# Layers of attention, mixture and experts on one core: the second count reads the score tile that is copied, and the front, the layer-0 attention and the experts get PSUM banks and SBUF of their own

## The chip, the cores and the metric

The kernel runs on one core of one Trainium2 chip. The metric is the device time in microseconds (us) of one launch, the median of several runs. The work is eight batches of 512 tokens with 128 features, all computed by the one core.

## What is computed

The reference, cut to its four stages (each with a layer norm in front of it):

```python
x = x + L0_attn(layernorm(x))   # 16 heads; q = [x Wq | x Wr], k = [x Wk | x Wr] per head (8 + 32 wide), softmax over 512 keys
x = x + L0_ffn(layernorm(x))    # one mixing matrix per batch: the top 2 of 8 low-rank experts, gated by token 0
x = x + L1_attn(layernorm(x))   # 8 heads; thr = the 51st largest score of each row, softmax over scores >= thr;
                                # then a gated mix of the result and of a "distilled" one
x = x + L1_ffn(layernorm(x))    # top-2 routing per token to 8 experts of 688 hidden units, 128 places each, gelu(x w0) * (x w1) wo
```

The costly parts are the layer-0 scores (64 tiles of 128x512 per batch, computed twice: once for the row maxima, once transposed for the exponent), the search for the 51st largest of 512 scores in 32 tiles of 128 rows, and the experts.

## The kernel before

Each batch `b` goes through five stages, each a Python generator per engine, whose every `yield` ends a step: `proj` (layer norm, layer-0 projections, their high and low half-precision parts written to DRAM and read back as the stacked tiles `k0s` and `q0s`), `attend` (layer-0 attention), `after` (output projection, layer-0 mixture, layer-1 projections, the variance of the scores), `mid` (the search for the threshold, layer-1 attention, routing, dispatch) and `experts`.

`in_order` runs them as a software pipeline, by an order written out per engine in `ORDER`. The table is passed once per period. The token `h1*3` means: three steps of `attend` for the batch that is one behind the newest. So one period holds the end of `mid` of the batch three behind (`m3`), `attend` of the batch one behind (`h1`), the search in `mid` of the batch two behind (`m2`), `proj` of the newest (`p0`), `experts` of the batch three behind (`e3`), `after` of the batch one behind (`f1`), and the first steps of `attend` of the newest (`h0`). An engine carries out its steps strictly in this order, so a step that waits holds up everything behind it.

The places that the change touches:

- **The search** (`mid`, L858 on TensorE, L1137 and L1147 on ScalarE, L1426 to L1446 on VectorE). A first trial threshold comes from the variance. For each of 32 tiles TensorE computes the scores (`score_rows`), ScalarE counts how many lie above the trial (a Sign with an accumulated sum, `count` with r = 0). Groups of eight tiles then get a second trial (`next`). Then there are two more passes of TensorE over all tiles: one is copied to SBUF (`rank`, `ranked`, four buffers), and VectorE takes row maximum, mask, eight largest, replace, eight largest from it; one is counted against the second trial (`count` with r = 1). That is 96 score tiles per batch.
- **Banks.** PSUM has eight banks of 128x512 f32. Layer-0 scores and maxima rotate over banks 0, 1, 2; bank 3 holds the layer-0 weighted sums; `proj` and `after` use banks 2 and 3; the search uses 4 and 5, layer-1 attention 4 to 7, the experts 0 and 1. In `steps0` a maximum tile (L763, reduced at L1296) and a score tile (L775, exponent at L1070) alternate, after a lead of `LEAD` = 19 maxima.
- **SBUF.** `front_arena` holds `q0s`, `k0s`, the probabilities, and in the same places the half-precision parts of `proj` (`dense0`) and the work of `after` (`full1`, `dense1`). Therefore the loads of `q0s` (L544 and L547, queued on SyncE) wait until `after` of the batch before has computed its variance (`var_psum`), and `attend` of a batch starts only after that load. The loads of `k0s` are issued earlier, in the middle of the experts.
- **Expert weights** stream through three slots (`STREAM` = 3); four DMAs per expert (L522) are issued when the expert three before has been computed (`ye_psum`).

Of the kernel before, what the change touches and what calls it, by code (L numbers as in the profile page):

```python
# [49 lines left out]
STREAM = 3  # L50
# [11 lines left out]
        "h1 f2 h1*3 e3 p0*2 e3*2 p0 e3*3 f1 e3 p0*2 e3*2 m2"),  # L62
# [10 lines left out]
    "ACT": (  # L73
# [6 lines left out]
    "DVE": (  # L80
# [33 lines left out]
def attention_steps(heads, maxima):  # L114
# [35 lines left out]
def rank_steps():  # L150


    def counts(r, g):

        return [("count", r, i) for i in range(g * GRP, (g + 1) * GRP)] + [("next", r, g)] * (r == 0)

    out, rest = [("first", 0, 0)] + counts(0, 0), []
    for r in range(2):
        for g in range(1 - r, TI // GRP):
            rest += counts(r, g)  # L160
    per = -(-len(rest) // (TI // 2))
    for i in range(0, TI, 2):
        out.append(("rank", 0, i))
        out += rest[:per]
        rest = rest[per:]
    return out
# [17 lines left out]
def two_layers(nc, a, out):  # L184
# [3 lines left out]
    with ExitStack() as ctx:  # L188
# [135 lines left out]
        dense1 = front_arena[:, 0:1536].bitcast(BF16).rearrange("p (w i t) -> p w i t", w=2, t=S)  # L324
        full1 = front_arena[:, 1536:2560].rearrange("p (w t) -> p w t", w=2)
        rest1 = front_arena[:, 2560:3584].rearrange("p (w t) -> p w t", w=2)
        ktok = front_arena[:, 3584:3840].bitcast(BF16).rearrange("p (t d) -> p t d", t=NT)
        gram = front_arena[:, 3840:3904].bitcast(BF16)
        qgram = front_arena[:, 2560:2816].bitcast(BF16)
# [91 lines left out]
        count_tile = signal("count_tile", 2 * TI)  # L421
# [36 lines left out]
        stream = [signal(f"stream_{n}") for n in range(STREAM)]  # L458
# [18 lines left out]
        def _(sp):  # L477
# [36 lines left out]
            def load_expert(n):  # L514
                e, slot = n % E1, n % STREAM
                ready = stream[slot]
                for dst, src in (
                        (w0[:, slot, 0:FH], a["L1_ffn_w0_kernel"][e]), (w1[:, slot, 0:FH], a["L1_ffn_w1_kernel"][e]),
# [5 lines left out]
            def proj(b):  # L524
# [1173 lines left out]
```

## Time and profile before

| | |
|---|---|
| median of 3 runs | 2363.93 us (2360.43 to 2365.91) |
| the profiled execution | 2365.86 us, of which 2364.1 us are the profiled span |
| VectorE busy | 1877.4 us, 79% |
| TensorE busy (matmul) | 1754.3 us, 74% |
| ScalarE busy | 1222.6 us, 52% |
| GpSimd busy | 115.8 us, 5% |
| mean granted TensorE clock | 0.827 |

The profile's page gives the busy time of each engine and its costliest groups of instructions by line. The trace behind it can be asked for the busy time in any stretch, for what each engine waited for, and for the instructions in order of time. Times in a trace are counted from the start of the span. A wait is shown as the engine's idle time in front of an instruction, with the instruction or DMA that ended it. A matmul's end is modelled, so TensorE's busy share is an upper one.

The last instruction of a batch on VectorE is the addition at L1650. In this execution it starts at about 680, 946, 1213, 1475, 1740, 1998, 2216 and 2361 us, which cuts the span into periods.

### The profile page before, as it was taken

Reading aid. Unit: us, or ns where it says so; the run is one execution under the profiler, and the core shown is the slowest. Engines: PE = TensorE matmul, PEld = TensorE weight load, DVE = VectorE, ACT = ScalarE, POOL = GpSimd, SP = SyncE. Lnnn points to the kernel's source line nnn. Section 1 sums busy time; section 2 is a strip of 40 time slices with the busy share of each in tenths; the row PEclk is TensorE's granted clock in tenths of the full one; section 3 lists DMA queues with packets and bytes.
Section 4 is the critical chain, followed back from the end, with each engine's and each line's share of the span. In section 5 each row is a group of like instructions: output and inputs, shape, how many; then the busy total and the mean of one; then the engine's idle time right before and its main releaser. Section 6 shows DMA issues by size and latency. Waiting matters only on the chain. (4 is left out here: it accounts for less than half of the span.)

```text
span 2364.1 us, 27232 instructions
## 1 busy us (share of the span) xinstructions
PE 1754.3 (74%) x8288; PEld 826.3 (35%) x8288; DVE 1877.4 (79%) x4281; ACT 1222.6 (52%) x2609; POOL 115.8 (5%) x146
## 2 busy tenths in 40 slices
PE   2564774878778787878778787878778786767658
PEld 1121121122642246222642256223643255215327
DVE  1535799799887988799887989899987988598662
ACT  1240773467625674467625673467625673466222
POOL 0001000100010000100010000100000000000000
PEclk8695885888879897897878898988877887768779
DMA  5424114010652036110552046100642022202103
GB/s 105 79 50 72 18 33 75 13 20 1 150 111 28 1 106 136 28 20 1 150 111 28 1 110 149 22 9 9 171 77 28 1 72 92 27 1 90 60 0 95
DMA packets 145924, 138.77 MB, mean 59 GB/s; under 512 B 13207, under 2 KB 129255, under 8 KB 145767
## 3 DMA queue, kind: packets, MB, share of 16 engines
q1 hardware_dynamic: 145774, 136.99, 27.0%
q8 instruction: 68, 1.11, 0.2%
q14 instruction: 82, 0.67, 0.1%
HBM read 115.39 MB, written 21.04 MB: 58 GB/s over the span
## 5 line engine op out<-in xcount | busy, mean ns | idle before, releaser
L1296 DVE TENSOR_REDUCE mx<-PS 128x1 f32<-128x512 f32 x512 | 337.3, 682 | 109.8 <-PE PS L763 107.7
L858 PE MATMUL PS<-back_arena 96*128 96x512 bf16 x768 | 318.5, 451 | 141.8 <-ACT back_arena L1137 94.9
L1137 ACT ACTIVATE back_arena<-PS,ntrial 128x512 bf16<-128x512 f32 x512 | 350.6, 696 | 95.3 <-PE PS L858 53.4
L1070 ACT ACTIVATE front_arena<-PS 128x512 f32<-128x512 f32 x512 | 290.9, 616 | 142.3 <-PE PS L775 139.1
L763 PE MATMUL PS<-front_arena 120*128 120x512 f16 x512 | 232.7, 467 | 84.6 <-DMA front_arena<-parts 57.2
L1157 ACT ACTIVATE back_arena<-PS 128x512 f32<-128x512 f32 x256 | 149.1, 597 | 274.6 <-PE PS L922 273.7
L1015 PE MATMUL PS<-xeT,w 128*128 128x128 f32 x1536 | 226.0, 301 | 30.0 <-DVE late_arena L1646 22.8
L775 PE MATMUL PS<-front_arena 121*128 121x512 f16 x512 | 206.7, 429 | 42.5 <-DVE mx L1296 25.2
L1545 DVE SCALAR_TENSOR_TENSOR back_arena<-PS,back_arena 128x512 f32<-128x512 f32 x256 | 167.6, 687 | 84.2 <-ACT back_arena L1157 83.5
L1015 PEld LDWEIGHTS PS<-xeT,w 128*128 128x128 f32 x1536 | 210.2, 212 | 53.6 <-DVE late_arena L1646 25.9
L858 PEld LDWEIGHTS PS<-back_arena 96*128 96x128 bf16 x768 | 75.7, 104 | 380.7 <-ACT back_arena L1137 204.0
L1432 DVE SCALAR_TENSOR_TENSOR back_arena<-back_arena,trial 128x512 f32<-128x512 f32 x256 | 181.9, 743 | 0.0
L1147 ACT ACTIVATE back_arena<-PS 128x512 f32<-128x512 f32 x256 | 145.9, 609 | 63.0 <-issue 29.6
L1442 DVE MATCH_REPLACE8 back_arena<-back_arena 128x512 f32<-128x512 f32 x256 | 171.3, 675 | 0.0
L1438 DVE MAX8 back_arena<-back_arena 128x8 f32<-128x512 f32 x256 | 167.0, 682 | 0.0
L1446 DVE MAX8 back_arena<-back_arena 128x8 f32<-128x512 f32 x256 | 166.0, 681 | 0.0
L785 PE MATMUL PS<-front_arena,vaug 128*32 128x512 f32 x1024 | 160.7, 704 | 0.6
L1426 DVE TENSOR_REDUCE rowmax<-back_arena 128x2 f32<-128x1024 f32 x128 | 154.6, 1208 | 0.6
L992 PE MATMUL PS<-wo,late_arena 128*128 128x128 f32 (+1 forms) x768 | 126.3, 313 | 24.8 <-DVE late_arena L1646 24.8
L922 PE MATMUL PS<-back_arena 99*128 99x512 bf16 x256 | 110.0, 429 | 32.5 <-DVE back_arena L1545 16.8
L992 PEld LDWEIGHTS PS<-wo,late_arena 128*128 128x128 f32 (+1 forms) x768 | 113.0, 216 | 45.7 <-issue 32.8
L763 PEld LDWEIGHTS PS<-front_arena 120*128 120x128 f16 x512 | 52.6, 104 | 196.2 <-issue 93.8
(236 smaller groups left out, 2269.4 us busy)
## 6 DMA issues: line engine op xcount, KB each, us to landing
w<-in_L_ffn_w_kernel SPq DMA_DIRECT2D x128, 344.0 KB, 3.6
front_arena<-parts SPq DMA_DIRECT2D x48, 512.0 KB
wo<-in_L_ffn_wo_kernel SPq DMA_DIRECT2D x64, 320.0 KB, 4.1
parts<-front_arena SPq DMA_DIRECT2D x24, 768.0 KB, 5.3
back_arena<-parts SPq DMA_DIRECT2D x96, 128.0 KB, 6.3
front_arena<-parts SPq DMA_DIRECT2D x48, 128.0 KB
xin<-in_L_attn_x SPq DMA_DIRECT2D x8, 256.0 KB, 15.9
out<-xres SPq DMA_DIRECT2D x8, 256.0 KB, 3.6
```

Source lines behind the costliest of these rows:

```text
L763: pe.matmul(bank(to[0]), q0s[0:K0, h, qt * 128:(qt + 1) * 128], k0s[0:K0, h, :], start=True, stop=True).then_inc(tile_ready.sem, tile_read ...
L775: pe.matmul(bank(to[0]), k0s[0:K0 + 1, h, kt * 128:(kt + 1) * 128], q0s[0:K0 + 1, h, :], start=True, stop=True).then_inc(score0.sem, score ...
L858: return pe.matmul(bank(to), q1s[0:K1, h, qt * 128:(qt + 1) * 128], k1s[0:K1, h, :], start=True, stop=True)
L992: mm = pe.matmul(PS[:, 0, HALF:HALF + D], hid[0:n, e % 2, c, :], wo[0:n, (E1 * b + e) % STREAM, c, :], start=(c == 0), stop=(c == FC - 1))
L1015: mm = pe.matmul(PS[:, to, c * 128:(c + 1) * 128], weights[:, slot, cc:cc + 128], xeT[:, e * CAP:(e + 1) * CAP], start=True, stop=True)
L1070: act.activation(probs0[:, w % RING, :], bank(to[0]), ACT.Exp, scale=SCALE0).then_inc(prob0.sem, prob0.one())
L1137: act.activation(junk[:, n % 2, :], bank(4 + seen % 2), ACT.Sign, bias=ntrial[:, r, i:i + 1], accum_out=signs[:, r, i:i + 1]).then_inc(cou ...
L1296: dve.tensor_reduce(mx0[:, g:g + 1], bank(to[0]), AX.X, ALU.max).then_inc(tile_maxed.sem, tile_maxed.one())
L1432: dve.scalar_tensor_tensor(work[:, j % 2, :], ranked[:, j % 4, :], trial[:, 1, j:j + 1], ranked[:, j % 4, :], ALU.is_le, ALU.mult).then_in ...
L1438: used(j, dve.max(below[:, j, 0:8], work[:, j % 2, :]))
L1442: used(j, dve.match_replace(work[:, j % 2, :], below[:, j, 0:8], work[:, j % 2, :], -3.0e38))
L1545: dve.scalar_tensor_tensor(p, bank(4 + to[1]), 0.0, p, ALU.is_ge, ALU.mult).then_inc(prob1.sem, prob1.one())
```

## The change

1. **The second count.** The separate pass of 32 score tiles for `count` with r = 1 is gone. ScalarE reads each `rank` tile twice in a row: it copies it to `ranked`, then counts it against the second trial. So a `rank` tile now waits for the second trial of its group, and its bank is freed by the count. VectorE's work in the search is unchanged.
2. **Banks.** Layer-0 scores and maxima rotate over banks 0 and 1 only, the weighted sums use bank 2, `proj` and `after` share bank 3, and the experts use 6 and 7. Every projection now waits for the one before to be read. `wk1` and `wq1` become two steps.
3. **SBUF.** `dense0` and the work of `after` move to a new `front_work`. `k0s` and `q0s` are loaded together, as soon as all layer-0 scores of the batch before are computed (`score0`). `attend` of the next batch no longer waits for the variance.
4. **Expert weights.** Two slots in place of three, with `w0` and `w1` (`up_loaded`, freed by `gate_up`) apart from `wo` (`down_loaded`, freed by `ye_psum`).
5. **The order** of all engines is a new one.
6. The DMA scratch of the compiler object is set to 8192.

```diff
-STREAM = 3
+STREAM = 2
 ORDER = {
     "SP": (
-        "h1 f2 h1*3 e3 p0*2 e3*2 p0 e3*3 f1 e3 p0*2 e3*2 m2"),
+        "h1 f2 p0*2 h1*3 p0 e3*17 p0 m2 f1"),
     "PE": (
...
-        "h1*7 m2 h1*3 m2*2 h1*6 m2 h1*6 m2 h1*5 m2*2 h1*3 m2*2 h1*2 m2*3 p0 e3*2 p0*2 e3 m2*2 p0 e3 p0 m2 e3 "
-        "p0*2 e3 m2 p0 e3 f1 e3 f1 e3 m2*3 e3 m2 e3 m2 f1 e3 m2*2 f1 m2*2 f1 m2 e3 m2*2 e3 m2 e3 m2 f1 e3 f1 "
-        "e3 f1*2 m2*2 e3 m2*3 f1 m2 e3 m2*2 e3 m2 e3 f1 e3*2 f1*2 e3*3 m2 h0*3 m2 h0*2 m2 h0*8 m2*3 h0"),
+        "h1*5 m2*2 h1*2 m2 h1 m2 h1*2 f1 m2 f1 e3 f1 e3 f1 e3 m2 e3 h0*3 e3*3 m2 e3*4 m2 e3*13 h0*2 f1 m2 f1 "
+        "m2 f1 h0 m2 f1*4 m2*5 f1 m2 h0 m2*2 f1 m2*4 f1 h0 m2*2"),
...
     "DVE": (
...
+        "m2 h1 m2*2 h1 m2 h1 m2*2 h1 m2*2 h1 m2*3 h1 m2 h1 m2 h1 m2*2 h1 m2*2 h1 m2*2 h1 m2 h1 m2 h1 m2*19 h1 "
+        "m2*22 h1 m2*8 f1 m2 e3 f1 e3 m2*2 f1 m2 e3 f1 m2*3 e3 m2*3 e3 m2*6 e3 m2*2 e3 m2*2 e3 m2*5 e3 m2*3 "
...
-        out[n] = (*step, [(filled + i) % 3 for i in range(fill)])
+        out[n] = (*step, [(filled + i) % (2 if maxima else 3) for i in range(fill)])
...
-        dense0 = front_arena[:, 8192:11264].bitcast(F16).rearrange("p (w i t) -> p w i t", w=2, t=S)
+        front_work = sb("front_work", [128, 3904])
+        dense0 = front_work[:, 0:3072].bitcast(F16).rearrange("p (w i t) -> p w i t", w=2, t=S)
...
@@ sync: proj
                 sp.wait_ge(parts0_out.sem, parts0_out.at(b, 32))
+                if b:
+                    sp.wait_ge(score0.sem, score0.at(b, 0))
                 for dst, own, parts in ((k0s, 1, (0, 1, 0)), (q0s, 0, (0, 0, 1))):
-                    if own == 0:
-                        yield
-                        if b:
-                            sp.wait_ge(var_psum.sem, var_psum.at(b - 1, 1))
-                            sp.wait_ge(parts1_out.sem, parts1_out.at(b - 1, 16))
...
@@ sync: experts
                     if n + STREAM < B * E1:
+                        sp.wait_ge(gate_up.sem, gate_up.at(b, 2 * e + 2))
+                        load_up(n + STREAM)
+                    yield
+                    if n + STREAM < B * E1:
                         sp.wait_ge(ye_psum.sem, ye_psum.at(b, e + 1))
-                        load_expert(n + STREAM)
+                        load_down(n + STREAM)
...
@@ tensor: attend
                 yield
-                pe.wait_ge(lo0.sem, lo0.at(b, 2 + NT))
                 pe.wait_ge(v0_ready.sem, v0_ready.at(b, 1))
-                if b >= 1:
-                    pe.wait_ge(var1_ready.sem, var1_ready.at(b - 1, 1))
-                if b >= 3:
-                    pe.wait_ge(out_ready.sem, out_ready.at(b - 3, 1))
+                if b:
+                    attended(b - 1)
                 pe.wait_ge(stack0.sem, stack0.at(b + 1, 0))
...
@@ tensor: mid
-                        free[n % 2] = (counted, count_tile.count)
+                        free[n % 2] = (counted, count_tile.count + rank_tile.count)
...
-                            free[n % 2] = (rank_copied, rank_tile.count)
+                            free[n % 2] = (counted, count_tile.count + rank_tile.count)
...
@@ scalar: mid
+                def count(at, r, i):
+                    n = counted.count
+                    if n >= 2:
+                        act.wait_ge(counted.sem, n - 1)
+                    act.activation(junk[:, n % 2, :], bank(4 + at % 2), ACT.Sign, bias=ntrial[:, r, i:i + 1],
+                                   accum_out=signs[:, r, i:i + 1]).then_inc(counted.sem, counted.one())
...
                     elif what == "rank":
+                        act.wait_ge(trial_ready.sem, trial_ready.at(b, 2 + i // GRP))
...
                             act.activation(ranked[:, j % 4, :], bank(4 + seen % 2), ACT.Identity
                                            ).then_inc(rank_copied.sem, rank_copied.one())
+                            count(seen, 1, j)
```

## Rows read from the trace of the kernel before

**Rows 1.** The page: the span, and each engine's busy time, share and instructions.
```profile
span 2364.1 us, 27232 instructions
PE 1754.3 (74%) x8288; PEld 826.3 (35%) x8288; DVE 1877.4 (79%) x4281; ACT 1222.6 (52%) x2609; POOL 115.8 (5%) x146
```

**Rows 2.** Stretches: length, busy of PE, PEld, DVE, ACT, POOL, clock, DMA share, GB/s.
```profile
1213.00:1475.00 262.00, 209.96 (x1034) 101.91 (x1034) 232.41 (x535) 153.30 (x327) 14.09 (x14) 0.87 0.30 66
1740.00:1998.00 258.00, 207.92 (x1008) 100.55 (x1007) 225.26 (x512) 148.24 (x319) 11.39 (x9) 0.84 0.18 45
2216.00:2361.00 145.00, 102.02 (x577) 61.62 (x577) 63.65 (x172) 38.48 (x72) 1.01 (x1) 0.86 0.13 39
```

**Rows 3.** Waits of VectorE in 1213:1475: total us, times, longest.
```profile
DVE xres L1650 <- PE PS L1030: 7.2, 2, 3.8
DVE back_arena L1545 <- ACT back_arena L1157: 6.7, 9, 1.3
DVE mx L1296 <- PE PS L763: 3.3, 5, 1.1
DVE xres L1264 <- PE PS L710: 1.8, 3, 1.0
DVE late_arena L1646 <- ACT late_arena L1205: 1.7, 2, 1.2
DVE front_arena L1288 <- ACT front_arena L1050: 1.7, 2, 1.1
DVE small L1328 <- ACT small L1095: 1.4, 1, 1.4
```

**Rows 4.** The page's costliest groups: busy us, mean ns, idle before and its releaser.
```profile
L858 PE MATMUL PS<-back_arena 96*128 96x512 bf16 x768 | 318.5, 451 | 141.8 <-ACT back_arena L1137 94.9
L775 PE MATMUL PS<-front_arena 121*128 121x512 f16 x512 | 206.7, 429 | 42.5 <-DVE mx L1296 25.2
L1545 DVE SCALAR_TENSOR_TENSOR back_arena<-PS,back_arena 128x512 f32<-128x512 f32 x256 | 167.6, 687 | 84.2 <-ACT back_arena L1157 83.5
```

**Rows 5.** SyncE in order of time: the loads of k0s and q0s of batch 0, of q0s of batch 1, and 1192:1204.
```profile
43.53 0.34 SPq L544 DMA_DIRECT2D front_arena<-parts  x1
...
202.10 0.30 SPq L544 DMA_DIRECT2D front_arena<-parts  x1
...
1192.87 0.37 SPq L544 DMA_DIRECT2D front_arena<-parts  x1
...
1202.48 0.83 SPq L522 DMA_DIRECT2D w<-in_L_ffn_w_kernel  x2
```

**Rows 6.** TensorE in order of time: its first layer-0 tiles of batches 0 and 1.
```profile
74.98 1.44 PE L763 MATMUL PS<-front_arena 120*128 120x512 f16 x3 [36.71 <-DMA front_arena<-parts]
...
218.59 2.58 PE L763 MATMUL PS<-front_arena 120*128 120x512 f16 x5 [16.53 <-DMA front_arena<-parts]
```

**Rows 7.** The expert loads issued in 1202:1205, to landing; stretches, as in rows 2.
```profile
DMA to landing us min/median/max: 11.0/11.6/12.4
91.00:150.00 59.00, 50.04 (x244) 13.04 (x243) 32.81 (x53) 37.41 (x70) 0.00 (x0) 0.97 0.00 1
```

**Rows 8.** ScalarE in order of time: exponents, and two counts in a row.
```profile
1094.78 1.57 ACT L1070 ACTIVATE front_arena<-PS 128x512 f32<-128x512 f32 x3
...
1407.59 0.68 ACT L1137 ACTIVATE back_arena<-PS,ntrial 128x512 bf16<-128x512 f32 x1
...
1408.25 0.69 ACT L1137 ACTIVATE back_arena<-PS,ntrial 128x512 bf16<-128x512 f32 x1
```

**Rows 9.** VectorE in order of time: the last pair of tiles of a search, and the batch's last addition.
```profile
1197.44 1.20 DVE L1426 TENSOR_REDUCE rowmax<-back_arena 128x2 f32<-128x1024 f32 x1
1198.56 0.55 DVE L1646 TENSOR_TENSOR late_arena<-PS,late_arena 128x384 f32<-128x384 f32 x1
...
1204.33 0.69 DVE L1472 TENSOR_TENSOR back_arena<-back_arena,trial 128x512 f32<-128x512 f32 x1 [0.20 <-DVE back_arena L1446]
...
1212.46 0.69 DVE L1650 TENSOR_TENSOR xres<-PS,xres 128x512 f32<-128x512 f32 x1 [3.44 <-PE PS L1030]
```

More of the change, by code:

```diff
@@ L150, in rank_steps, with counts @@
 def rank_steps():
[L153 to L161, printed above, removed]
+    def counts(g):
+        return [("count", 0, i) for i in range(g * GRP, (g + 1) * GRP)] + [("next", 0, g)]
+    out, rest = [("first", 0, 0)] + counts(0), []
+    for g in range(1, TI // GRP):
+        rest += counts(g)
     for i in range(0, TI, 2):
         out.append(("rank", 0, i))
-        out += rest[:per]
-        rest = rest[per:]
+        out += rest[:3]
+        rest = rest[3:]
     return out
@@ L797, in after @@
                     pe.wait_ge(v0_ready.sem, v0_ready.at(b + 1, 1))
-                turn(otok[0], o_turned[0], 2)
+                turn(otok[0], o_turned[0], 3)
                 yield
@@ L804, in after @@
                 pe.wait_ge(xn_ready[0].sem, xn_ready[0].at(b, 1))
-                turn(xn[0], xnT_psum[0], 2)
+                turn(xn[0], xnT_psum[0], 3)
                 yield
@@ L816, in after @@
                 pe.wait_ge(xn_ready[0].sem, xn_ready[0].at(b, 2))
-                turn(xn[0], xnT_psum[0], 2)
+                turn(xn[0], xnT_psum[0], 3)
                 yield
@@ L820, in after @@
                 pe.matmul(bank(3), wk1[:], xnT[0][:], start=True, stop=True).then_inc(proj1.sem, proj1.one())
-                pe.matmul(bank(2), wq1[:], xnT[0][:], start=True, stop=True).then_inc(proj1.sem, proj1.one())
                 yield
                 pe.wait_ge(full1_ready.sem, full1_ready.at(b, 1))
+                pe.matmul(bank(3), wq1[:], xnT[0][:], start=True, stop=True).then_inc(proj1.sem, proj1.one())
+                yield
+                pe.wait_ge(full1_ready.sem, full1_ready.at(b, 2))
                 by_tokens(3, xnT[0], wv1[:], proj1)
@@ L1006, in experts @@
                     if u % 2 == 0:
-                        pe.wait_ge(stream[slot].sem, 64 * ((E1 * b + e) // STREAM + 1))
-                    for weights, freed, ready, to in ((w0, gelu_ready, up_psum, 0), (w1, hid_ready, gate_up, 1)):
+                        pe.wait_ge(up_loaded[slot].sem, 32 * ((E1 * b + e) // STREAM + 1))
+                    for weights, freed, ready, to in ((w0, gelu_ready, up_psum, 6), (w1, hid_ready, gate_up, 7)):
                         if u >= 1:
                             pe.wait_ge(freed.sem, freed.at(b, u))
-                        if to == 0 and u % 2 == 1 and e >= 1:
+                        if to == 6 and u % 2 == 1 and e >= 1:
                             pe.wait_ge(ye_ready.sem, ye_ready.at(b, e))
@@ L1048, in proj @@
                     yield
+                    if b >= 2 and i == 0:
+                        act.wait_ge(parts1_out.sem, parts1_out.at(b - 1, 0))
                     act.wait_ge(proj0.sem, proj0.at(b, i + 1))
-                    act.activation(dense0[:, 0, i, :], bank(2 + i % 2), ACT.Identity, bias=bias0[:, i:i + 1]
+                    act.activation(dense0[:, 0, i, :], bank(3), ACT.Identity, bias=bias0[:, i:i + 1]
                                    ).then_inc(hi0.sem, hi0.one())
@@ L1077, in attend @@
                             act.wait_ge(av_turned[0].sem, av_turned[0].at(b, g))
-                        act.activation(avs[0][:], bank(3), ACT.Identity
+                        if b and g == 0:
+                            act.wait_ge(y_psum[0].sem, y_psum[0].at(b - 1, 1))
+                        act.activation(avs[0][:], bank(2), ACT.Identity
                                        ).then_inc(av_copied[0].sem, av_copied[0].one())
@@ L1101, in after @@
                     yield
+                    if w and b < B - 1:
+                        act.wait_ge(parts0_out.sem, parts0_out.at(b + 2, 0))
                     act.wait_ge(proj1.sem, proj1.at(b, 2 - w))
-                    act.activation(full1[:, w, :], bank(2 + w), ACT.Identity, bias=bias1[:, w:w + 1]
+                    act.activation(full1[:, w, :], bank(3), ACT.Identity, bias=bias1[:, w:w + 1]
                                    ).then_inc(full1_ready.sem, full1_ready.one())
@@ L1299, in attend @@
                         yield
+                        if b and g == 0:
+                            dve.wait_ge(o_turned[0].sem, o_turned[0].at(b, 0))
                         normalise(0, b, g, DH0, to[0])
@@ L1316, in after @@
                 dve.wait_ge(gate_psum.sem, gate_psum.at(b, 1))
-                step(dve.tensor_copy(small[:, 0:8], PS[:, 2, 0:E0]))
+                step(dve.tensor_copy(small[:, 0:8], PS[:, 3, 0:E0]))
                 step(dve.max(gate_val[:], small[:, 0:8]))
@@ L1379, in after @@
                     dve.wait_ge(gcol_ready.sem, gcol_ready.at(b, 0))
[L1380 to L1381 removed]
+                step(dve.tensor_scalar(gcol_front[:], PS[:, 3, 256:257], bgp1[:, 0:1], None, ALU.add))
+                dve.tensor_tensor(gram[:], PS[:, 3, 0:128], head_block[:], ALU.mult
                                   ).then_inc(gram_ready.sem, gram_ready.one())
@@ L1454, in mid @@
                 for what, r, i in steps_rank:
-                    if what == "count":
-                        done += 1
+                    done += {"count": 1, "rank": 2}.get(what, 0)
                     if what == "first":
```

117 lines of the change are left out of this document (61 added, 56 removed), and 32 rows, old and new, of the table ORDER.

## The prediction

> **What bounds the kernel now.** I read the busy times first [rows 1]. VectorE is the busiest engine with 79%, TensorE follows with 74%, ScalarE has 52%. No engine is full, so I cut the span at the last addition of each batch and looked at single periods [rows 2]. From 1213 to 1475 us VectorE is busy for 232.4 of 262 us, TensorE for 210.0, ScalarE for 153.3. The full periods before and after look alike. The period from 1740 has no projection any more, the next one no layer-0 attention either, and the last one, 145 us, is the end of a single batch in which VectorE is busy for 63.7. So a full period is VectorE's work plus 29.6 us in which VectorE stands. That is all a change can take that leaves VectorE's instructions as they are, and this one does leave them: the search, the maxima, the layer-1 mask and the small steps are the same in number and shape.
>
> The waits of VectorE say where these 29.6 us lie [rows 3]. One half of the 7.2 us in front of L1650 belongs to the period before. That leaves 3.8 us for the experts' combination, 6.7 us for the layer-1 masks that wait for ScalarE's exponent, 3.3 us for maxima that wait for TensorE, and 6.6 us for the steps of proj, after and experts (1.8 + 1.7 + 1.7 + 1.4). The rest is in gaps of some tenths that every order has. None of the large waits names the search's counts.
>
> **Part 1, the second count.** It removes 32 of 96 search tiles per batch on TensorE, 32 x 0.451 = 14.4 us per period or 115 us in all [rows 4]. ScalarE loses nothing, for the 64 counts and the 32 copies stay. TensorE isn't the bound, so the 14.4 us are worth what waits they end. TensorE's search tiles are themselves released by ScalarE [rows 4], and VectorE's pairs of tiles stand without a gap in the search: a pair takes 6.9 us from 1197.44 to 1204.33 with an expert product of 0.55 us in it [rows 9]. I cost this part at nothing by itself. It adds one thing: VectorE's row maximum needs two copies, and now a count lies between them (0.66 us from one to the next [rows 8]). That shows only at the first pair, where ScalarE isn't ahead: +0.5 us per period.
>
> **Part 2, the order and the banks.** What the new order does to each wait of rows 3:
> - Layer-1 masks, 6.7 us. The gaps arise where several masks follow each other with no maximum between them: a mask takes 0.69 us [rows 4], the chain of two matmuls, exponent and mask about 1.1 us per tile. The new order spreads 13 maxima and the last steps of after over the 32 tiles. About ten tiles still stand bare, with some 2 us of other work among them, and 10 x 0.4 - 2 = 2 us stay: -4.8 us (bounds -6.7 and 0).
> - Maxima that wait for TensorE, 3.3 us, and the mixing step behind them. The six projections move here, so TensorE gets more to do, but VectorE gets their six low parts to fill with: -1.5 us (bounds -3.3 and +3).
> - Steps of proj, after and experts, 6.6 us. The projections leave the experts' stretch, and the gate's exponent comes after the last expert's, with 4 us of search and maxima in front of its reader: -3.6 us.
> - The combination, 3.8 us. From the last expert product at 1198.56 to the addition at 1212.46 are 13.9 us [rows 9]. In the new order VectorE has 3.6 us of search, two maxima, 1.4 us of search and 4 us of gating in that time, 10.5 us in all: 2.9 us stay, -0.9 us.
> - Layer-0 scores now have one bank in turn with the maxima. One score then needs a matmul (0.43 us [rows 4]), an exponent (0.5 to 0.6 [rows 8]) and two hand-overs, about 1.2 us, where it took 59/64 = 0.92 us when attention ran alone [rows 7]. In a full period VectorE does at least 1.4 us, mostly 3 us, of other work per score, so this is hidden. In the first period nothing hides it: 45 x 0.28 + 5 = +17 us there.
> - New waits: at the end of attention ScalarE has 18 exponents, 7 counts and three rank pairs in front of the last score. At 0.53 us (three take 1.57 [rows 8]), 0.66 and 2.4 us that makes 9.5 + 4.6 + 7.3 + 1.5 for the rest and 2 for gaps, 25 us behind the last maximum. VectorE's normalisation then waits 1 to 2 us and the residual 1 us. The second residual of after, now right behind the combination, waits 0.7 us for the mixing matmuls. Together +2.7 us.
>
> Sum without the loads: -10.8 + 0.5 + 2.7 = -7.6 us per period.
>
> **Part 3, the loads of k0s and q0s.** This is the dear term. All twelve DMAs are now issued at the last layer-0 score. For batch 0, with the queue empty, the first was issued at 43.53 and the first maximum tile ran at 74.98: 31.5 us; the six of q0s alone took from 202.10 to 218.59, 16.5 us [rows 5, 6]. They overlapped with the experts and the combination; k0s was loaded earlier. So in the new kernel they land 25 + 0.3 + 31.5 = 57 us after the last maximum. TensorE's order places the wait for them (h0*3) after the fourth half-expert, in front of the fifth. VectorE needs that fifth one after: six pairs and a half of the search (6.35 us each without the product) and a last row maximum, 41.5 us; two second trials and two normalisations, 2.6; residual with variance, standardising and gate steps of after, 5.7; four expert products, 2; waits, 2: 54 us. Behind the load, TensorE still does two maxima and the expert half, then ScalarE the gelu, 2 to 3 us. The weights of that expert are queued behind the load as well: such ones, issued at 1202.48, took 11.0 to 12.4 us to land behind q0s [rows 5, 7], so another 1 to 2 us. VectorE stands for 57 + 2.5 + 1.5 - 54 = 7 us; as ScalarE may be a little faster I take 6 (bounds 0, if the last score comes 7 us sooner, and 15, half of the load, if VectorE runs out of search tiles too, whose matmuls are behind the same wait).
>
> The Trainium skill, "DMA: Bandwidth & Descriptors", Specifications, gives 435 GB/s as the ceiling of the fabric and 512 B as the least size for line rate; the runs here are 1 KB. By it the 3.9 MB would take 9 us (an estimate from that page) and no stall would be left. The two loads in the trace went at a quarter of that, and the trace decides. It is the second rival.
>
> **Part 4, two weight slots.** No wait for weights is among VectorE's [rows 3], and beside the search an expert has time enough. Only at the very end, where the experts run alone, I allow +1 us (bounds 0 and 5). The DMA scratch changes nothing that these rows show.
>
> **The sum.** Five periods with projections: 5 x (-7.6 + 6) = -8. The period from 1740 has no load to wait for: -7.6. The first two: attention of batch 0 loses 17 us, but the next attention no longer waits for after (the 16.5 us in front of its first tile go [rows 6], and the load starts earlier), and after of batch 0 is then held by the same wait: -4 together. The last two: -1 for the combination, +1 for the slots, 0. Total about -20 on the profiled 2365.9 us, hence 2346; the median of the runs is 1.9 us below the profiled execution, hence **2344 us**.
>
> **The rivals.**
> - *The load is covered* (0.17). If the twelve DMAs land in under 24 us, or the last score comes sooner, the 6 us vanish in five periods: 2344 - 30 = 2314, and about 2305 if the layer-1 gaps close too. For it: the wait is placed where it must cost nothing if the load takes about 27 us. Against it: 31.5 us with an empty queue.
> - *The load is exposed and TensorE is stopped with it* (0.26): slower. The place is the wait in front of the fifth half-expert. If VectorE stands 15 us there, five periods give 5 x (15 - 7.6) = +37, and with -7.6, -4 and 0 for the others +25: 2389. It decides against the change from (5 x 7.6 + 7.6 + 4)/5 = 10 us on. For it: search, experts and after all lie behind that wait in TensorE's order. Against it: my count above.
> - *Nothing moves* (0.12): the change takes work from an engine that isn't the bound, and what the order wins it pays back at the load: 2364.
> - *The forecast* (0.45): 2344, by itself 2325 to 2358.
>
> **Range and chances.** The low end lies below the first rival, 2300; the high end above the second, 2400. A measurement of this kernel tells about 0.2% from no change. Faster by more: 0.43 of the forecast and the 0.17, 0.60. Within: 0.13, slower by more: 0.27.
>
> **What would show it.** TensorE's search group shrinks from 768 to 512 matmuls while VectorE's busy time stays near 1877 us. VectorE's waits in front of L1545's group fall to some 2 us per period. In front of the fifth expert product of a period stands a wait of 3 to 9 us, and TensorE's first layer-0 tile of a period is released by the DMA of the stacked tiles. The score stage of batch 0 takes 76 instead of 59 us. If no wait on that DMA shows and the time is above 2360, the mistake is in the gaps of part 2; if it stops VectorE for over 10 us, the second rival holds.

## The result and the profile after

The changed kernel takes 2446.78 us (median of four runs, 2443.7 to 2452.15), the kernel before beside it 2362.18 (2358.43 to 2365.91): a ratio of 1.036, interval [1.034, 1.038]. The prediction was 2344, faster; it is slower by 85 us, and outside the range of 2300 to 2400. The page of the changed kernel, with the rows that answer to [rows 1] and [rows 4]:

```profile
span 2441.7 us, 26558 instructions
...
PE 1741.1 (71%) x8032; PEld 797.0 (33%) x8032; DVE 1886.3 (77%) x4281; ACT 1171.2 (48%) x2585; POOL 118.7 (5%) x146
...
L1318 DVE TENSOR_REDUCE mx<-PS 128x1 f32<-128x512 f32 x512 | 347.2, 684 | 166.3 <-PE PS L767 164.1
...
L767 PE MATMUL PS<-front_arena 120*128 120x512 f16 x512 | 224.5, 452 | 185.0 <-DMA front_arena<-parts 91.1
L864 PE MATMUL PS<-back_arena 96*128 96x512 bf16 x512 | 225.8, 467 | 137.2 <-ACT back_arena L1139 130.7
...
L1568 DVE SCALAR_TENSOR_TENSOR back_arena<-PS,back_arena 128x512 f32<-128x512 f32 x256 | 168.1, 686 | 68.0 <-ACT back_arena L1177 67.2
...
L1669 DVE TENSOR_TENSOR late_arena<-PS,late_arena 128x384 f32<-128x384 f32 x128 | 71.0, 554 | 105.4 <-PE PS L1019 97.6
```

VectorE executes the same 4281 instructions. Its busy time is 9 us longer (1886.3 us, 1877.4 before), so of the 78 us of span 69 are time in which it stands. TensorE's search group has shrunk from 768 to 512 matmuls (L864), and the idle time in front of the layer-1 masks is less (L1568, 68.0 us; 84.2 before). But it has grown in front of the maxima (L1318, 166.3 us) and of the expert products (L1669, 105.4). In the kernel before these two were 109.8 and 57.2:

```profile
L1296 DVE TENSOR_REDUCE mx<-PS 128x1 f32<-128x512 f32 x512 | 337.3, 682 | 109.8 <-PE PS L763 107.7
...
L1646 DVE TENSOR_TENSOR late_arena<-PS,late_arena 128x384 f32<-128x384 f32 x128 | 70.6, 551 | 57.2 <-PE PS L1015 42.3 <-ACT late_arena L1205 14.4
```

By batch: the last addition starts at 680, 946, 1212, 1475, 1739, 1998, 2216 and 2361 us in the kernel before, at 714, 981, 1253, 1523, 1796, 2059, 2287 and 2438 in the changed one. So 34 us are lost up to the end of batch 0, then 1, 6, 7, 10, 3, 10 and 6. The first and the last two of these need a second look. Two stretches of the kernel before, then the same two of the changed one (length, busy of PE, PEld, DVE, ACT, POOL, clock, DMA share, GB/s):

```profile
0.00:680.00 680.00, 443.38 (x1890) 177.74 (x1890) 487.07 (x1083) 318.94 (x676) 38.90 (x74) 0.79 0.32 62
1998.00:2216.00 218.00, 150.24 (x679) 77.06 (x677) 168.88 (x377) 104.16 (x234) 8.10 (x6) 0.77 0.20 48
```

```profile
0.00:714.00 714.00, 443.20 (x1789) 169.75 (x1790) 477.10 (x1042) 306.39 (x666) 36.94 (x69) 0.82 0.30 57
2059.00:2287.00 228.00, 150.62 (x684) 76.81 (x682) 178.93 (x408) 104.27 (x240) 9.59 (x7) 0.74 0.20 50
```

Before the first addition VectorE now has 41 instructions and 10 us of work less (477.1 us, 487.1 before), so it stands 44 us longer there, not 34. The work comes back at the end: 10 us more in the last period but one (178.9, 168.9 before) and 5 in the last (68.4, 63.7 before). Of the 17 us that the last two periods lose, 15 are this moved work.

Further stretches of the changed kernel, the first the score stage of batch 0 to answer to the 59 us of [rows 7], the others to answer to [rows 2]:

```profile
105.00:191.00 86.00, 64.51 (x260) 16.59 (x264) 37.06 (x58) 42.48 (x76) 0.00 (x0) 0.96 0.06 19
...
1254.00:1523.00 269.00, 206.68 (x997) 97.28 (x997) 232.74 (x534) 145.05 (x323) 14.42 (x14) 0.86 0.30 64
...
1796.00:2059.00 263.00, 207.82 (x981) 94.42 (x980) 227.15 (x514) 141.50 (x315) 13.45 (x13) 0.82 0.17 43
...
2287.00:2438.00 151.00, 102.83 (x580) 62.44 (x579) 68.43 (x182) 38.39 (x72) 1.01 (x1) 0.83 0.14 45
```

In the full period VectorE's busy time is 232.7 us (232.4 before), and it stands 36.3 us instead of 29.6. VectorE's waits there (total us, times, longest), to answer to [rows 3]:

```profile
DVE late_arena L1669 <- PE PS L1019: 12.0, 7, 8.4
DVE mx L1318 <- PE PS L767: 9.0, 10, 1.6
DVE back_arena L1568 <- ACT back_arena L1177: 4.4, 6, 1.2
...
DVE xres L1284 <- PE PS L717: 1.1, 1, 1.1
...
DVE front_work L1310 <- ACT front_work L1056: 0.8, 1, 0.8
DVE late_arena L1669 <- ACT late_arena L1225: 0.7, 1, 0.7
...
DVE xres L1673 <- PE PS L1034: 0.4, 1, 0.4
```

The combination (L1673) stands 0.4 us where it stood 3.8, the masks 4.4 where they stood 6.7. Against that the maxima went from 3.3 to 9.0 us, and 12.0 us of waits for the experts' up matmuls (L1019, the products with `w0` and `w1`) are new; they were 0.3 before. The longest of these, 8.4 us, seen in order of time (start, duration, engine and line, and in brackets the idle time ahead with its releaser):

```profile
1440.14 0.33 SPq L546 DMA_DIRECT2D front_arena<-parts  x1
...
1453.94 3.00 SPq L549 DMA_DIRECT2D front_arena<-parts  x1
...
1460.27 0.84 SPq L518 DMA_DIRECT2D w<-in_L_ffn_w_kernel  x2
...
1472.94 1.01 PE L767 MATMUL PS<-front_arena 120*128 120x512 f16 x2 [5.84 <-DMA front_arena<-parts]
...
1475.39 2.93 PE L1019 MATMUL PS<-xeT,w 128*128 128x128 f32 x12 [1.45 <-DMA w<-in_L_ffn_w_kernel]
...
1478.43 0.56 DVE L1669 TENSOR_TENSOR late_arena<-PS,late_arena 128x384 f32<-128x384 f32 x1 [8.35 <-PE PS L1019]
```

The twelve DMAs of k0s and q0s are issued from 1440.14 on, TensorE's first tile from them runs at 1472.94, 32.8 us later, and then it still waits 1.45 us for expert weights issued behind them.

### The profile page after: what moved, and what is told of

The parts are those of the page before. It is cut to its first block and busy times, and to the rows that moved or that the text cites. A ratio compares the mean times of both kernels' runs of the same rounds, so it can differ in the third digit from the quotient of the medians.

```text
span 2441.7 us, 26558 instructions
## 1 busy us (share of the span) xinstructions
PE 1741.1 (71%) x8032; PEld 797.0 (33%) x8032; DVE 1886.3 (77%) x4281; ACT 1171.2 (48%) x2585; POOL 118.7 (5%) x146
## 5 line engine op out<-in xcount | busy, mean ns | idle before, releaser
L1318 DVE TENSOR_REDUCE mx<-PS 128x1 f32<-128x512 f32 x512 | 347.2, 684 | 166.3 <-PE PS L767 164.1
L1078 ACT ACTIVATE front_arena<-PS 128x512 f32<-128x512 f32 x512 | 304.2, 613 | 208.2 <-PE PS L779 207.1
L864 PE MATMUL PS<-back_arena 96*128 96x512 bf16 x512 | 225.8, 467 | 137.2 <-ACT back_arena L1139 130.7
L1019 PE MATMUL PS<-xeT,w 128*128 128x128 f32 x1536 | 225.7, 301 | 51.5 <-ACT ye L1215 26.4
L779 PE MATMUL PS<-front_arena 121*128 121x512 f16 x512 | 216.9, 429 | 40.7 <-ACT front_arena L1078 30.6
L1019 PEld LDWEIGHTS PS<-xeT,w 128*128 128x128 f32 x1536 | 203.5, 208 | 80.3 <-issue 50.8
L1177 ACT ACTIVATE back_arena<-PS 128x512 f32<-128x512 f32 x256 | 149.3, 596 | 155.0 <-PE PS L927 154.4
L1568 DVE SCALAR_TENSOR_TENSOR back_arena<-PS,back_arena 128x512 f32<-128x512 f32 x256 | 168.1, 686 | 68.0 <-ACT back_arena L1177 67.2
L1166 ACT ACTIVATE back_arena<-PS 128x512 f32<-128x512 f32 x256 | 155.5, 607 | 56.9 <-DVE back_arena L1456 48.4
L789 PE MATMUL PS<-front_arena,vaug 128*32 128x512 f32 x1024 | 176.0, 768 | 0.7
L1669 DVE TENSOR_TENSOR late_arena<-PS,late_arena 128x384 f32<-128x384 f32 x128 | 71.0, 554 | 105.4 <-PE PS L1019 97.6
L864 PEld LDWEIGHTS PS<-back_arena 96*128 96x128 bf16 x512 | 51.8, 103 | 306.2 <-ACT back_arena L1139 274.7
L1225 ACT ACTIVATE late_arena<-PS 128x384 f32<-128x384 f32 x128 | 63.0, 493 | 160.5 <-PE PS L1019 160.4
L779 PEld LDWEIGHTS PS<-front_arena 121*128 121x128 f16 x512 | 49.9, 99 | 275.5 <-ACT front_arena L1078 151.8
```

The lines of the kernel that those rows point to most:

```text
L779: pe.matmul(bank(to[0]), k0s[0:K0 + 1, h, kt * 128:(kt + 1) * 128], q0s[0:K0 + 1, h, :], start=True, stop=True).then_inc(score0.sem, score ...
L789: mm = pe.matmul(PS[32 * j:32 * j + 32, 2, :], vaug0[:, kt, 4 * g + j, :], probs0[:, (first + j) % RING, :], start=(kt == 0), stop=(kt == ...
L864: return pe.matmul(bank(to), q1s[0:K1, h, qt * 128:(qt + 1) * 128], k1s[0:K1, h, :], start=True, stop=True)
L1019: mm = pe.matmul(PS[:, to, c * 128:(c + 1) * 128], weights[:, slot, cc:cc + 128], xeT[:, e * CAP:(e + 1) * CAP], start=True, stop=True)
L1078: act.activation(probs0[:, w % RING, :], bank(to[0]), ACT.Exp, scale=SCALE0).then_inc(prob0.sem, prob0.one())
L1318: dve.tensor_reduce(mx0[:, g:g + 1], bank(to[0]), AX.X, ALU.max).then_inc(tile_maxed.sem, tile_maxed.one())
```

## The experiments

Ratios are to the kernel before, run in turns on the same chip. The theory when they began: the counts are free, the 34 us of the start come from the projections on one bank and the layer-0 scores on two, and the 6 to 10 us of a period from the load and from the two banks. The counts and the banks were tried each by itself first.

**count_alone.** The kernel before, with the second count on the shared tile and nothing else. Its own order would deadlock with it, so the first rank pair and counts 8 to 11 had to be moved behind the dispatch on TensorE and ScalarE.

```diff
-                            free[n % 2] = (rank_copied, rank_tile.count)
+                            free[n % 2] = (counted, count_tile.count + rank_tile.count)
...
+                        act.wait_ge(trial_ready.sem, trial_ready.at(b, 2 + i // GRP))
                         for j in (i, i + 1):
...
+                            count(seen, 1, j)
```

> The kernel before, with only the shared score tile: ScalarE copies a rank tile and counts it in a row, the 32 extra search matmuls per batch are gone, the old order stays (only the first pair and four counts are moved behind the dispatch, since the pair now needs the second trial). Theory (the part is worth nothing, TensorE isn't the bound): 2355 to 2370 us against 2362. Rival (copy and count in a row hold the row maximum or the score exponents, and this is what made the changed kernel slow): above 2385 us.

Measured 2458.46 us, ratio 1.043 [1.039, 1.048]. The prediction's "nothing by itself" doesn't hold under the old order. Of its page:

```profile
L1301 DVE TENSOR_REDUCE mx<-PS 128x1 f32<-128x512 f32 x512 | 337.9, 682 | 179.0 <-PE PS L761 177.2
...
L856 PE MATMUL PS<-back_arena 96*128 96x512 bf16 x512 | 225.1, 479 | 183.6 <-ACT back_arena L1125 180.4
```

TensorE does a third fewer search tiles, yet stands longer in front of them, 183.6 us, nearly all for ScalarE's counts (141.8 in [rows 4]), and what it issues next in its fixed order, the maxima's tiles, comes late to VectorE (L1301, 179.0 us). The granted clock was also lower in these runs (0.796 to 0.814; 0.825 to 0.839 in those of the kernel before beside them, whose run at 0.825 took 16 us more than that at 0.839). What part of the 100 us that is wasn't separated.

**before_moved.** To part the move from the tile: the kernel before, with all its three passes, and the moved steps alone. It ran after count_from_copy, whose 22 us its expectation names.

```diff
-h1*5 m2*4 m3 h1*3 m2 m3 h1*2 m3 h1*2 m3 m2*2 m3 h1*2 m2 m3 h1*2 m3 h1*3 m3 h1*3 m2
+h1*5 m2*4 m3 h1*3 m3 h1*2 m3 h1*2 m3*2 h1*2 m3 h1*2 m3 h1*3 m3 m2*4 h1*3 m2
```

> The kernel before, with its own three passes of score tiles, and with only those steps moved that the run with the shared tile under the old order had to move: the first rank pair and counts 8 to 11 behind the dispatch's transposes on TensorE and ScalarE. Theory M, that the move is what cost most of the 100 us there (freeing the bank by the copy had given back only 22): 2415 to 2445. Theory S, that the shared tile costs it by itself (two ScalarE operations of a pair back to back, the tiles of both passes bunched in TensorE's order): 2350 to 2375.

Measured 2385.34 us, ratio 1.010 [1.007, 1.013]. Neither number was met: the move costs 25 us, a quarter. The other 73 us of count_alone (79 by the ratios) come with the shared tile under this order.

**count_from_copy.** count_alone, with the pair copied before the wait for the second trial, the bank freed by the copy, and the counts reading the copy in SBUF.

```diff
-                            free[n % 2] = (counted, count_tile.count + rank_tile.count)
+                            free[n % 2] = (rank_copied, rank_tile.count)
...
+                        act.wait_ge(trial_ready.sem, trial_ready.at(b, 2 + i // GRP))
+                        act.wait_ge(rank_copied.sem, rank_copied.count)
+                        for j in (i, i + 1):
+                            count(ranked[:, j % 4, :], 1, j)
```

> The kernel before with the shared score tile alone (2458 us), but ScalarE copies a pair of score tiles without waiting for the second trial, the copy frees the bank, and the second count reads the copy in SBUF. No work of TensorE is added. Theory, that the 100 us were the bank held through copy and count and the copy's wait for the trial: back to 2350 to 2385. Rival, that they were the steps moved behind the dispatch in TensorE's and ScalarE's order: stays above 2430.

Measured 2435.82 us, ratio 1.034 [1.031, 1.037]. The number is the rival's, but its reason, the moved steps, accounts for only 25 us (before_moved). The held bank and the wait for the trial are 22 of the 73 us. The remaining 50 (56 by the ratios) aren't explained by it. That they come from two counts on ScalarE's path between a pair and the layer-0 work behind it, where the counts stood apart before, is argued only.

**after_from_copy.** The same edit in the changed kernel.

> The changed kernel with the same edit: the pair copied without waiting for the second trial, the bank freed by the copy, the second count from the copy. Theory, that the new order spaces the search's tiles so that the held bank costs little: 2435 to 2450, as the changed kernel. Rival, that the held bank costs here what it cost under the old order, in part: 2390 to 2430, with the search's matmuls waiting less for ScalarE's count.

Measured 2458.56 us, ratio 1.047 [1.042, 1.051], slower than the changed kernel's 1.036 and above both expectations. Freeing the bank sooner gains nothing under the new order and costs time, 12 us by the medians, 25 by the ratios. About half of the 12 lies in the last period but one, where VectorE waits 11.3 us for up matmuls instead of 5.9; why is open. So the bank held through copy and count isn't where the changed kernel loses its time. The changed kernel with three passes of its own was not tried; what the shared tile gives or costs in the new order stays open.

**first_batch_banks.** The changed kernel; in batch 0 alone the projections alternate between banks 2 and 3, and layer 0 rotates over banks 0, 1 and 4.

```diff
-                    if i >= 1:
-                        pe.wait_ge(lo0.sem, lo0.at(b, i))
-                    pe.matmul(bank(3), w, xnT[2][:]
+                    free_at = i - (b == 0)
+                    if free_at >= 1:
+                        pe.wait_ge(lo0.sem, lo0.at(b, free_at))
+                    pe.matmul(bank(proj_bank(b, i)), w, xnT[2][:]
```

> The changed kernel with batch 0 alone on more banks: its projections alternate over banks 2 and 3, its layer-0 maxima and scores rotate over banks 0, 1 and 4, as no other batch needs bank 4 yet. Order and all other batches are as in the changed kernel. Theory (the fewer banks made the start slow: first maximum tile at 88 instead of 75 us, score stage 86 instead of 59 us): 25 to 35 us less, 2412 to 2422 us. Rival (the start is late because after of batch 0 and attention of batch 1 wait for the load, whenever attention of batch 0 ends): the stage is shorter, but less than 12 us of it reach the end, above 2435 us.

Measured 2406.18 us, ratio 1.019 [1.015, 1.023]: 40 us back, more than the 34 of the start. The last addition of batch 0 comes at 680 again. TensorE's projections in the changed kernel, and then, of this run, its first layer-0 tiles and the score stage:

```profile
27.01 2.07 PE L746 MATMUL PS<-xnT,wq 128*128 128x512 f32 x2 [0.69 <-ACT xnT L1050]
30.73 2.04 PE L746 MATMUL PS<-xnT,wk 128*128 128x512 f32 x2 [1.66 <-DVE front_work L1310]
34.43 2.04 PE L746 MATMUL PS<-xnT,wr 128*128 128x512 f32 x2 [1.66 <-DVE front_work L1310]
```

```profile
75.92 5.57 PE L772 MATMUL PS<-front_arena 120*128 120x512 f16 x10 [36.76 <-DMA front_arena<-parts]
```

```profile
93.00:161.00 68.00, 56.11 (x260) 16.27 (x263) 35.37 (x57) 40.88 (x75) 0.00 (x0) 0.97 0.07 24
```

With one bank every projection waits 1.66 us for the low part of the one ahead, and the first layer-0 tile runs at 87.92 instead of 74.98 us [rows 6], 13 us later; with two banks it runs at 75.92. The score stage takes 86 us with two banks, 68 with three. It took 59 before [rows 7], but the new order also puts the six projections of batch 1 into it, so 18 us of the difference belong to the bank and 9 to the order.

**late_u0 and third_bank.** A third bank for layer 0 in every batch, from the 40th maximum on: bank 6, free between the dispatch and the experts. Expert 0's first up matmuls, which the changed kernel issues amid the scores, had to go behind layer 0's output matmul; late_u0 has that move alone, so the two differ by the bank (and the waits that guard it).

```diff
+            out[n] = (*step[:4], [6 if k == 2 else k for k in to])
...
-m3 h1*2 e3*2 h1*2 m2 ... f1 m2 f1 e3 f1
+m3 h1*4 m2 ... f1 m2 f1 e3*3 f1
```

> The changed kernel with a third bank for the layer-0 maxima and scores of every batch from the 40th maximum on: bank 6, which is free between the dispatch and the experts. For that the first half-expert is moved from there to just in front of the second. Theory (with two banks each maximum tile waits for the reduction of the one before, and VectorE then waits for the tile: 9.0 us of waits in front of the maxima in the period from 1254 against 3.3 before): 4 to 6 us less in each of seven periods, 2405 to 2420 us. Rival (TensorE's own order holds the tiles, and the banks don't matter): within 6 us of 2446.8.

> The changed kernel with one step of TensorE moved: expert 0's first up matmuls in front of its second, behind layer 0's output matmul, as the run with the third bank had it besides the bank. Theory, that the 55 us of that run came from the bank: 2440 to 2452, no change. Rival, that the moved matmuls gave part of it: below 2430.

Measured: third_bank 2391.59 us, ratio 1.016 [1.011, 1.020]; late_u0 2432.87, ratio 1.029 [1.026, 1.032]. third_bank is below both of its expectations. Of the 55 us (48 by the ratios) 14 to 16 belong to the moved matmuls (the rival of late_u0 was nearly right) and 32 to 41 to the bank. Two waits of VectorE and one of TensorE, first in late_u0 from 1250 to 1519, then in third_bank from 1213 to 1480:

```profile
DVE late_arena L1669 <- PE PS L1019: 9.3, 5, 6.5
DVE mx L1318 <- PE PS L767: 8.2, 11, 1.3
...
PE PS L767 <- DVE mx L1318: 7.0, 9, 1.7
```

```profile
DVE late_arena L1683 <- PE PS L1033: 11.3, 5, 8.4
DVE mx L1332 <- PE PS L779: 4.8, 8, 1.3
...
PE PS L779 <- DVE mx L1332: 2.1, 2, 1.7
```

With two banks TensorE waits 7.0 us for earlier reductions before it can fill a bank again, with three 2.1. VectorE's waits for the maxima's tiles fall from 8.2 to 4.8 us; they were 9.0 in the changed kernel. The load's stall, 8.4 at its longest, stays.

**third_first.** Both bank repairs.

> The changed kernel with both bank repairs at once: in every batch a third bank (6) for layer 0's scores from the 40th maximum on, and in batch 0 two banks in turn for the projections and three for layer 0 throughout. Theory, that both take away the same delay of the start (batch 0's last addition came at 688 with the one and at 680 with the other, at 714 in the changed kernel) and only the first acts in the periods: about 8 us off the run with the third bank, 2375 to 2388. Rival, that the two gains (55 and 40 us) are of different time and add: 2345 to 2358.

Measured 2377.1 us, ratio 1.009 [1.007, 1.012]: the two repair in part the same start, as the theory had it.

**late_h0.** The changed kernel; TensorE's wait for the load and the two maxima behind it go behind the combination.

```diff
-... f1 e3 m2 e3 h0*3 e3*3 m2 e3*4 m2 e3*13 h0*2 f1 ...
+... f1 e3 m2 e3*4 m2 e3*4 m2 e3*13 h0*5 f1 ...
```

> The changed kernel (2446.8 us) with one edit of the order: TensorE waits for k0s and q0s and does the next batch's first two maxima behind the experts' combination, not in front of the fifth half-expert; VectorE reduces these two behind its last addition. Theory P (only TensorE's wait in the middle of the experts holds VectorE, 8.35 us in the period from 1254): the wait goes, about 8 us in each of five periods, 2400 to 2415 us. Theory W (the weights of the fifth half-expert stand in the DMA queue behind the 12 loads and land 2.5 us after them): only 1 to 3 us per period go, 2430 to 2445 us.

Measured 2449.47 us, ratio 1.037 [1.032, 1.041]. No gain, above both theories, though the wait is no longer ahead of the half-expert:

```profile
1482.99 2.93 PE L1019 MATMUL PS<-xeT,w 128*128 128x128 f32 x12 [6.43 <-DMA w<-in_L_ffn_w_kernel]
1486.03 0.56 DVE L1669 TENSOR_TENSOR late_arena<-PS,late_arena 128x384 f32<-128x384 f32 x1 [6.49 <-PE PS L1019]
```

TensorE now waits 6.43 us for the weights themselves. The load holds VectorE through the weights that are queued behind it, wherever TensorE's own wait stands.

**short_load.** third_first; from batch 1 on each of the twelve DMAs moves one head of sixteen, so later batches work on batch 0's values in the other heads.

```diff
+                        hs = H0 if b == 0 else 1
-                        sp.dma_start(dst[DR * blk:DR * (blk + 1), :, :],
+                        sp.dma_start(dst[DR * blk:DR * (blk + 1), 0:hs, :],
```

> The changed kernel with both bank repairs (2377 us), and from batch 1 on each of the twelve DMAs of k0s and q0s moves one head of sixteen: the stack's other heads keep batch 0's values, so the output is wrong and the time shows what the burst costs. Theory, that the burst of 31 us holds up the experts' up weights and nothing else: the wait of 6.1 us in VectorE's experts stretch goes and each of six periods is 4 to 7 us shorter: 2335 to 2353, below the kernel before. Rival, that the weights' own loads through two slots are as late without it: 2368 to 2380.

Measured 2428.27 us, ratio 1.028 [1.025, 1.031], slower, against both. The total can't be used: the strange scores send some batches into the branch that redoes odd rows (8036 matmuls instead of 8032; three periods have a wait of 10 to 12 us for its result, and VectorE has 10 us more work in each). The first period has its full work and no such wait. First the stretch and VectorE's waits for the up matmuls in short_load, then both in third_first:

```profile
649.00:905.00 256.00, 198.59 (x1005) 93.47 (x1004) 233.28 (x535) 144.97 (x323) 14.44 (x14) 0.90 0.20 53
```

```profile
DVE late_arena L1689 <- PE PS L1039: 2.8, 4, 1.4
```

```profile
673.00:938.00 265.00, 206.48 (x1000) 97.71 (x999) 233.15 (x534) 144.82 (x323) 14.42 (x14) 0.86 0.29 65
```

```profile
DVE late_arena L1688 <- PE PS L1038: 7.8, 5, 5.0
```

The period is 9 us shorter, 5 of them in these waits. The rest is spread over small gaps, and the granted clock was also higher there (0.90 against 0.86), so 9 us is an upper bound for what the load costs a period.

**third_first_spread.** third_first with the wait of late_h0, and the twelve DMAs as six pairs, each ahead of one expert's up loads.

```diff
-h1 f2 p0*2 h1*3 p0 e3*17 p0 m2 f1
+h1 f2 p0*2 h1*3 p0 e3*2 p0 e3*2 p0 e3*2 p0 e3*2 p0 e3*2 p0 e3*7 p0 m2 f1
```

> The run before this one, with the twelve DMAs of k0s and q0s no longer in one burst: six pairs on SyncE's queue, each ahead of one expert's up weights, and TensorE's wait for them with the first two maxima behind the combination. Theory, that the stall of 8 us in the experts is the up weights standing behind the burst in the DMA engines: the stall goes and 5 to 8 us come off each of the six periods, 30 to 48 us in all, 2335 to 2350. Rival, that the late maxima then hold VectorE at the head of the next period instead: a stall of 6 us or more at the first maxima, and no change beyond 8 us from the run before.

Measured 2426.32 us, ratio 1.030 [1.027, 1.033]. In the period from 1232 to 1509:

```profile
DVE late_arena L1690 <- PE PS L1040: 19.4, 10, 3.9
```

The one stall of 5 to 6 us became ten small waits, 19.4 us together. The likely reason is argued, not shown: with two slots, weights can only be loaded when an expert is done, and now each set stands behind a pair. Late maxima, the rival's place, don't show.

**late_q0s.** The same with two halves: k0s where the burst was, q0s behind the loads that expert 5 frees, ahead of the next batch's first up loads.

```diff
-h1 f2 p0*2 h1*3 p0 e3*17 p0 m2 f1
+h1 f2 p0*2 h1*3 p0 e3*12 p0 e3*5 p0 m2 f1
```

> The changed kernel with both bank repairs, the burst in two: the six DMAs of k0s where they are, the six of q0s ahead of expert 6's up loads for the next batch, and TensorE's wait for them with the first two maxima behind the combination. Theory, that half the burst ahead of the weights delays them by about 15 us less, and the other half lands under the last experts: 2350 to 2368. Rival, that any DMA between the weights delays them (as in the run with six pairs, 2426): 2385 or more.

Measured 2355.03 us, ratio 0.998 [0.996, 0.999]. Its period from 1184 to 1446, and VectorE's largest waits for TensorE in it:

```profile
1184.00:1446.00 262.00, 204.69 (x1002) 96.28 (x1002) 233.49 (x534) 144.88 (x323) 14.42 (x14) 0.86 0.30 64
```

```profile
DVE mx L1339 <- PE PS L786: 5.8, 7, 1.5
DVE late_arena L1690 <- PE PS L1040: 2.8, 4, 1.4
DVE xres L1305 <- PE PS L731: 2.3, 2, 1.3
```

The waits for the up matmuls are at 2.8 us, as with the short load. Moving u0, the banks and the halved load (with the late wait, which alone gained nothing) take the ratio from 1.036 to 1.029, 1.009 and 0.998. The gain over the kernel before lies at the start: the last addition of batch 0 comes at 657 instead of 680 us, while the four full periods take 263 us each, where they took 265 on average. The last three periods take 20 us more than before; 16 of these are VectorE's busy time, as work has moved there in this order. This version holds the change's shared tile, its bank split for the experts and its two slots, and is level with the kernel before or a little faster; it is the fastest of all that ran.

## Why the prediction was wrong

**What bounds the kernel** held: VectorE's instructions stayed, and 69 of the 78 us of loss are VectorE standing.

**Part 2, "this is hidden"** was the first step that failed. The prediction priced two banks at +17 us in the first period, for the score stage alone, and at zero in a full period, because VectorE "does at least 1.4 us, mostly 3 us, of other work per score". In the full period the maxima stand 9.0 us instead of the 3.3 - 1.5 = 1.8 it arrived at, and a third bank takes them from 8.2 (late_u0) to 4.8. The count of other work was an average. It doesn't say whether that work lies where TensorE waits for a bank, and TensorE does wait: 7.0 us for reductions with two banks, 2.1 with three. In the first period the +17 was about right for what it priced: 86 against 68 us is 18 for the bank, and the stage's other 9 us come from the projections in it. But the 13 us for the six projections on one bank were not in the sum at all. They stand at the very start, where VectorE has nothing to fill them with, and the prediction looked at one bank for them in no sentence.

**Part 2, the other waits** were right in direction. The masks gave back 2.3 us (4.8 said), the combination 3.4 (0.9 said), the steps of proj, after and experts 6.6 - 1.1 - 0.8 - 0.7 = 4.0 (3.6 said). But the 7.6 us that part 2 and part 1 gave a period without the load never appear: with banks and load mended (late_q0s) a full period is 2 us shorter than before.

**Part 3** was near in size and half right in mechanism: 8.4 us of stall where 6 was taken, within its bounds; 32.8 us of load where 31.5 was. The prediction had TensorE's wait for the stack as the cause and the weights behind it as "another 1 to 2 us". late_h0 shows that they are two covers of one stall: with the first gone, the second is 6.4 us. The waits for up matmuls make 12.0 us in all; the 3.6 besides the stall were in no term. When the burst is cut or halved (short_load, late_q0s), 2.8 of such waits are left, so some 9 of the 12 go with the load. Why 2.8 are left, where 0.3 were before, is open.

**Part 1, "nothing by itself"**, is wrong under the old order, where the shared tile comes with 73 us; in the new order its price is open. The prediction read that ScalarE releases the search tiles, and looked at VectorE's gapless pairs in the search [rows 9], but not at what stands behind a search tile in TensorE's order, where 94.9 us of waiting for the counts [rows 4] were already the largest item.

**Part 4 and the last two periods**: 0 said, +17 measured, of which 15 are work of VectorE that has moved there from ahead of the first addition. The weight slots were not tried alone. In the last period VectorE waits 30.6 us for up matmuls in both kernels, so the +1 allowed there doesn't show.

**The sum** counted five periods with projections, and the fifth lies ahead of 680 us: the changed kernel has 11.9 us of waits for up matmuls there too. Against the forecast the profiled run came out this far off: up to the end of batch 0, -6 said (-4 and one period of -1.6) and +34 measured; the next four periods, -6 said and 1 + 6 + 7 + 10 = +24 measured; the period from 1739, -8 said and +3 measured; the last two, 0 said and +17 measured. The rival of the exposed load had the sign, but its point of decision, a stall of 10 us per period, was not reached by the single stall (8.4); the banks made the difference. The range left them out, since no bound was given to "hidden" in a full period.

The Trainium skill, "DMA: Bandwidth & Descriptors", Specifications, would have had the burst in 9 us (an estimate from its 435 GB/s). It took 32.8 us here, as the trace of before had said. The prediction calls this its second rival; it bears on the first, the covered load.

## What to carry to other kernels

A PSUM bank shared by two producers in fixed orders is not costed by the mean work between its uses: price one bank less by the stretch where the engines run alone (here 13 and 18 us in batch 0), and give the term an upper bound elsewhere too. A burst of DMAs costs what is queued behind it. Here moving the reader's wait gained nothing (late_h0), splitting the burst around the loads that are needed soonest did (late_q0s), and splitting it into six pieces between them cost more than the burst (third_first_spread). Taking matmuls from an engine that isn't the bound can even cost time (count_alone); that it does so because the tile that stays waits for more steps of another engine in a fixed order is shown for 22 of the 73 us and argued for the rest. When a new order moves steps across the line that cuts the span into periods, compare the busy time of the periods as well as their length.

## What the runs showed of the hardware

From the first issue of k0s and q0s (3.9 MB) to TensorE's first tile from them it is 31.5 us for batch 0 [rows 5, 6] and 32.8 in a period. In neither case do the DMA engines have this load alone: the expert loads follow in SyncE's order, at 59.39 us for batch 0 and at 1460.27 in the period. That first expert load and the stretch of batch 0's load in the kernel before, then the stretch of the changed kernel:

```profile
59.39 1.72 SPq L522 DMA_DIRECT2D w<-in_L_ffn_w_kernel  x2
...
43.50:75.00 31.50, 0.02 (x1) 0.05 (x2) 0.00 (x0) 0.00 (x0) 0.00 (x0) 0.50 1.09 167
```

```profile
1440.00:1473.00 33.00, 18.80 (x96) 12.84 (x96) 27.67 (x68) 15.53 (x36) 2.27 (x2) 0.74 1.03 153
```

The DMA engines are busy all through both (shares 1.09 and 1.03) and move 167 and 153 GB/s.

SyncE's own issues lengthen in the burst: the first five of the twelve take 0.31 to 0.39 us each, the last 3.00, and the expert loads behind them are issued after that, 20 us after the first.

Cut to one head in sixteen, the same twelve DMAs leave a period with a granted clock of 0.90 where the full burst has 0.86; the busy shares of TensorE were much alike (198.6 of 256 us, 206.5 of 265).
